# Softplus through a PSUM bank, ten of sixteen products on GpSimd, and state copies on ScalarE, in a selective-scan kernel

## What was changed

Softplus's logarithm of run r goes to the two PSUM banks of the C rows (for run 0 to the banks of Y; for run 1 it stays in SBUF), and `log1p`, `dlt` and `cumsum` read and write it there. The banks are borrowed between the last VectorE product of a run and the first of the next, so the first VectorE product of a run moves from n = 0 to n = 5, and the slots of cubic, log1p, dlt and cumsum move to n = 3, 2, 3 and 4. Ln follows directly on Square in ScalarE's order. VectorE makes 6 of the 16 products and GpSimd 10. The copy of the last state column goes from GpSimd to ScalarE, ahead of the Sigmoid that refills the slot.

```diff
--- before.py
+++ after.py
@@ -52,13 +52,14 @@
 RING = 12
 BLOCK = 4
 CRING = 6
-BY_POOL = (1, 3, 4, 6, 8, 10, 11, 13, 15)
-BY_DVE = (0, 2, 5, 7, 9, 12, 14)
+BY_POOL = (0, 1, 2, 3, 4, 7, 10, 11, 14, 15)
+BY_DVE = (5, 6, 8, 9, 12, 13)
 Y_BANK, V_BANK, C_BANK = 0, (2, 4), 6
 
 LAG, LEAD, Y_AT = 3, 3, 3
 DT_AT, DT_USED = 9, 12
-CUBIC_AT, LOG1P_AT, DLT_AT, CUMSUM_AT, UX_AT = 5, 5, 6, 7, 13
+FIRST_CUBIC_AT, FIRST_LOG1P_AT, FIRST_DLT_AT, FIRST_CUMSUM_AT = 5, 5, 6, 7
+CUBIC_AT, LOG1P_AT, DLT_AT, CUMSUM_AT, UX_AT = 3, 2, 3, 4, 13
 LN_1E12 = 27.631021115928547
 CUB_SCALE = 3 ** -0.5
 LOG_MARGIN = 6e-8
@@ -155,6 +156,18 @@
         def two_banks(bank):
 
             return PS[:, bank:bank + 2, :].rearrange("p a n -> p (a n)")[:, 0:PC]
+
+        def log_at(r):
+
+            return two_banks(Y_BANK) if r == 0 else u(TL, PC) if r == 1 else two_banks(C_BANK)
+
+        def in_c_bank(r):
+
+            return 2 <= r < RUNS
+
+        def slot(r, first, later):
+
+            return first if r == 0 else later
 
         def piece_at(r):
 
@@ -455,7 +468,7 @@
                     pool.wait_ge(g_ready.sem, g_ready.at(b, t + 1))
                     nc.gpsimd.tensor_tensor(ring(G, t), ring(G, t), u(UX[r % 2], PC), ALU.mult)\
                         .then_inc(gu_ready.sem, 1)
-                    if r + 1 < RUNS and n == CUBIC_AT:
+                    if r + 1 < RUNS and n == slot(r, FIRST_CUBIC_AT, CUBIC_AT):
                         cubic(r + 1)
                     if r + 1 < RUNS and n == UX_AT:
                         dlt_x(r + 1)
@@ -463,10 +476,6 @@
                 def after_scan(t):
 
                     r, n = divmod(t, NSTATE)
-                    if carries(t):
-                        alone(pool, (scanned, scanned.at(b, t + 1)))
-                        last = G[t % RING] + (0 if r // 3 % 2 else PC - 1)
-                        nc.gpsimd.tensor_copy(CARRY[:, n:n + 1], U[:, last:last + 1]).then_inc(carried.sem, 1)
                     if n in BY_POOL:
 
                         turn, k = divmod(by_pool(t), CRING)
@@ -612,7 +621,9 @@
 
                 def softplus_ln(r):
                     act.wait_ge(sp_exp.sem, sp_exp.at(b, r + 1))
-                    f(u(TL, PC), u(CS[r % 2], PC), ACT.Ln, bias=small(ONE, 128)).then_inc(sp_ln.sem, 1)
+                    if in_c_bank(r):
+                        act.wait_ge(*product(b, (r - 2) * NSTATE + BY_DVE[-1]))
+                    f(log_at(r), u(CS[r % 2], PC), ACT.Ln, bias=small(ONE, 128)).then_inc(sp_ln.sem, 1)
 
 
 
@@ -661,7 +672,12 @@
                         if t >= RING:
                             act.wait_ge(*product(b, t - RING))
                             if carries(t - RING):
-                                act.wait_ge(*saved(b, t - RING))
+                                old = t - RING
+                                m = old % NSTATE
+                                last = G[old % RING] + (0 if old // NSTATE // 3 % 2 else PC - 1)
+                                act.wait_ge(scanned.sem, scanned.at(b, old + 1))
+                                f(CARRY[:, m:m + 1], U[:, last:last + 1], ACT.Copy).then_inc(carried.sem, 1)
+                                act.wait_ge(*saved(b, old))
                         f(ring(G, t), u(CS[r % 2], PC), ACT.Sigmoid, scale=NA[:, k:k + 1], bias=small(LNC, 128))\
                             .then_inc(g_ready.sem, 1)
 
@@ -670,8 +686,6 @@
                     for block_no in range(NSTATE // BLOCK):
                         parts = (guard, decay) if block_no % 2 == 0 else (decay, guard)
                         for part in parts:
-                            if ahead and block_no == 2 and part == decay:
-                                softplus_ln(r + 1)
                             if r == 0 and block_no == 1 and part == decay:
                                 act.wait_ge(pbc_in.sem, pbc_in.at(b))
                             for n in range(block_no * BLOCK, (block_no + 1) * BLOCK):
@@ -683,6 +697,7 @@
                             if ahead and block_no == 1 and part == decay:
                                 softplus_exp(r + 1)
                                 softplus_square(r + 1)
+                                softplus_ln(r + 1)
 
 
                 act.wait_ge(y_out.sem, y_out.at(b))
@@ -924,7 +939,7 @@
                 broadcast(0, 0, 0, V_BANK[0], b_full)
                 broadcast(0, 1, 0, V_BANK[1], b_full)
                 pe.wait_ge(dt_sb.sem, dt_sb.at(b, 2))
-                broadcast(0, 0, 1, C_BANK, c_full)
+                broadcast(0, BY_DVE[0], 1, C_BANK, c_full)
 
                 def add_y(t):
 
@@ -951,6 +966,10 @@
                         broadcast(*divmod(t + 2, NSTATE), 0, V_BANK[t % 2], b_full)
                     if t >= LAG:
                         add_y(t - LAG)
+                    if n == CUMSUM_AT and in_c_bank(r + 1):
+
+                        pe.wait_ge(cs_ready.sem, cs_ready.at(b, r + 2))
+                        broadcast(r, BY_DVE[0], 1, C_BANK, c_full)
                     if n in BY_DVE:
 
                         pe.wait_ge(*product(b, t))
@@ -958,7 +977,7 @@
                         r1, k1 = divmod(after, len(BY_DVE))
                         if dt_here and n == DT_AT:
                             dt_product(r + 2)
-                        elif r1 < RUNS:
+                        elif r1 < RUNS and not (k1 == 0 and in_c_bank(r1 + 1)):
                             broadcast(r1, BY_DVE[k1], 1, C_BANK, c_full)
                 for t in range(PIECES - LAG, PIECES):
                     add_y(t)
@@ -1154,22 +1173,22 @@
                 def log1p(r):
                     dve.wait_ge(sp_cubic.sem, sp_cubic.at(b, r + 1))
                     dve.wait_ge(sp_ln.sem, sp_ln.at(b, r + 1))
-                    v.scalar_tensor_tensor(out=u(TL, PC), in0=u(TL, PC), scalar=LOG_MARGIN, in1=u(TW, PC),
+                    v.scalar_tensor_tensor(out=log_at(r), in0=log_at(r), scalar=LOG_MARGIN, in1=u(TW, PC),
                                            op0=ALU.add, op1=ALU.min).then_inc(sp_log1p.sem, 1)
 
                 def dlt(r):
                     dve.wait_ge(sp_log1p.sem, sp_log1p.at(b, r + 1))
-                    v.scalar_tensor_tensor(out=u(DL[r % 2], PC), in0=u(DL[r % 2], PC), scalar=0.0, in1=u(TL, PC),
+                    v.scalar_tensor_tensor(out=u(DL[r % 2], PC), in0=u(DL[r % 2], PC), scalar=0.0, in1=log_at(r),
                                            op0=ALU.max, op1=ALU.add).then_inc(dlt_ready.sem, 1)
 
                 def cumsum(r):
                     q, i = divmod(r, 3)
                     dve.wait_ge(dlt_ready.sem, dlt_ready.at(b, r + 1))
-                    d, o = u(DL[r % 2], PC), u(CS[r % 2], PC)
+                    d, least, o = u(DL[r % 2], PC), log_at(r), u(CS[r % 2], PC)
                     if q % 2:
-                        d, o = d[:, ::-1], o[:, ::-1]
+                        d, least, o = d[:, ::-1], least[:, ::-1], o[:, ::-1]
                     last = CS[(r + 1) % 2] + (0 if q % 2 else PC - 1)
-                    v.tensor_tensor_scan(o, d, d, U[:, last:last + 1] if i else 0.0, ALU.add, ALU.max)\
+                    v.tensor_tensor_scan(o, d, least, U[:, last:last + 1] if i else 0.0, ALU.add, ALU.max)\
                         .then_inc(cs_ready.sem, 1)
 
                 def y_run(r):
@@ -1218,11 +1237,11 @@
                             dve.wait_ge(scanned.sem, scanned.at(b, t + 1))
                             dve.wait_ge(c_full.sem, c_full.at(b, by_dve(t) + 1))
                             v.tensor_tensor(ak, gk, two_banks(C_BANK), ALU.mult).then_inc(ch_dve.sem, 1)
-                        if r + 1 < RUNS and n == LOG1P_AT:
+                        if r + 1 < RUNS and n == slot(r, FIRST_LOG1P_AT, LOG1P_AT):
                             log1p(r + 1)
-                        if r + 1 < RUNS and n == DLT_AT:
+                        if r + 1 < RUNS and n == slot(r, FIRST_DLT_AT, DLT_AT):
                             dlt(r + 1)
-                        if r + 1 < RUNS and n == CUMSUM_AT:
+                        if r + 1 < RUNS and n == slot(r, FIRST_CUMSUM_AT, CUMSUM_AT):
                             cumsum(r + 1)
                 y_run(RUNS - 1)
 

```

## The program it belongs to

```python
dlt = jnp.einsum('bkrl,kdr->bkdl', dlt, dt_proj_w) + dt_proj_b[None, :, :, None]
dlt = jax.nn.softplus(dlt)
dA = dlt[..., None] * A_log[None, :, :, None, :]
phi = jnp.exp(-jnp.cumsum(dA, axis=3))
dbx = dlt[..., None] * jnp.swapaxes(b, 2, 3)[:, :, None] * xs[..., None]
h = phi * jnp.cumsum(dbx / (phi + 1e-12), axis=3)
y = jnp.einsum('bkdln,bknl->bkdl', h, c) + Ds[None, :, :, None]
```

## Where the time went without the edit

| | us |
|---|---|
| measured, median of 3 (lowest to highest) | 5653.98 (5653.42 to 5655.51) |
| profiled execution, its own time | 5637.09 |
| its span | 5635.3 |
| TensorE busy | 3916.7 (70%) |
| VectorE busy | 4635.3 (82%) |
| ScalarE busy | 3475.3 (62%) |
| GpSimd busy | 3869.0 (69%) |
| VectorE busy in 400 to 500 us | 99.02 of 100 |
| GpSimd busy in 400 to 500 us | 92.93 of 100 |
| ScalarE busy in 400 to 500 us | 73.33 of 100 |
| `cumsum` (L1172), mean of one in 400 to 1100 us | 1.985 |

### One profiled run, no edit

One profiled execution on the slowest core, in us unless ns is written; L12 is line 12 of the kernel. 1 busy time (PEld: TensorE's weight loads), 2 busy tenths in 40 slices (PEclk: granted clock), 3 DMA queues, 4 the chain that ended last, 5 costly groups with the idle time before them and its releaser, 6 DMA issues.

```text
span 5635.3 us, 52661 instructions
## 1 busy us (share of the span) xinstructions
PE 3916.7 (70%) x12696; PEld 1865.5 (33%) x12696; DVE 4635.3 (82%) x3901; ACT 3475.3 (62%) x3784; POOL 3869.0 (69%) x2948
## 2 busy tenths in 40 slices
PE   7766666667876666666787666666678766666667
PEld 4322222224532222222453222222245322222324
DVE  4599999984459999998445999999844599999984
ACT  4577777742457777774245777777424577777742
POOL 2299989870229998987022999898702399989870
PEclk9898989899789898989978989898997898989899
DMA  0122212110012112211001212221100121212210
GB/s 23 44 65 65 65 62 68 62 45 9 7 44 68 62 65 65 65 62 45 9 7 44 68 62 65 64 66 62 45 13 4 47 65 62 67 63 65 65 42 7
DMA packets 108686, 279.09 MB, mean 50 GB/s; under 512 B 21892, under 2 KB 21892, under 8 KB 107236
## 3 DMA queue, kind: packets, MB, share of 16 engines
q1 hardware_dynamic: 107908, 271.91, 15.8%
q10 hardware_dynamic: 448, 3.54, 0.2%
HBM read 262.39 MB, written 5.90 MB: 48 GB/s over the span
## 4 chain that ended last, share of the span: by engine, by line
DVE 34%; issue 31%; PE 28%; ACT 4%; POOL 2%; DVEq 1%; DMA 0%; ACTq 0%; POOLq 0%; SPq 0%
PE psum L746 14%; DVE work L1210 14%; DVE psum L1196 9%; PE psum L936 5%; DVE work L1157 3%; DVE work L1172 2%; PE psum L809 2%; DVE work L1220 1%; POOL work L456 1%; PE psum L918 1%; PE psum L793 1%; PE psum L901 1%; PE psum L880 1%; PE psum L828 1%; PE psum L873 1%
## 5 line engine op out<-in xcount | busy, mean ns | idle before, releaser
L456 POOL TENSOR_TENSOR work<-work 128x768 f32<-128x768 f32 x1152 | 2149.7, 1872 | 55.6 <-ACT work L665 55.6
L936 PE MATMUL psum<-work,packed_weights 128*128 128x512 f32 (+1 forms) x4608 | 1922.6, 545 | 94.1 <-DVE work L1181 46.9
L918 PE MATMUL psum<-b_c_split_rows,state_selectors 96*128 96x512 bf16 x3312 | 896.2, 356 | 1327.0 <-DVE work L1210 1253.7
L656 ACT ACTIVATE work<-work,neg_a 128x768 f32<-128x768 f32 x1152 | 1026.0, 930 | 1016.2 <-PE psum L936 1013.0
L1210 DVE TENSOR_TENSOR_SCAN work<-work,small,psum 128x768 f32<-128x768 f32 x768 | 1388.4, 1808 | 43.2 <-DVE psum L1196 1.9
L475 POOL TENSOR_TENSOR work<-work,c_rows_spread 128x768 f32<-128x768 f32 x648 | 1176.5, 1816 | 117.2 <-DVE work L1210 113.8
L936 PEld LDWEIGHTS psum<-work,packed_weights 128*128 128x128 f32 x4608 | 883.0, 213 | 929.1 <-issue 814.6
L1196 DVE TENSOR_TENSOR psum<-work,psum 128x768 f32<-128x768 f32 x1152 | 1083.5, 941 | 45.1 <-POOL work L456 38.8
L665 ACT ACTIVATE work<-work,small,neg_a 128x768 f32<-128x768 f32 x1152 | 1077.6, 1017 | 6.0 <-POOL small L469 2.3
L918 PEld LDWEIGHTS psum<-b_c_split_rows,state_selectors 96*128 96x128 bf16 x3312 | 222.7, 102 | 1947.1 <-DVE work L1210 1688.2
L1210 DVE TENSOR_TENSOR_SCAN work<-work,psum 128x768 f32<-128x768 f32 x384 | 671.1, 1748 | 7.5 <-ACT work L656 1.8
(11 more groups left out here) (140 smaller groups left out, 3741.6 us busy)
## 6 DMA issues: line engine op xcount, KB each, us to landing
c_rows_spread<-c_rows SPq DMA_DIRECT2D x1296, 192.0 KB, 3.3
b_c_split_rows<-work SPq DMA_DIRECT2D x48, 144.0 KB, 3.6
scan_input<-in_x SPq DMA_DIRECT2D x4, 864.0 KB, 6.4
out<-work ACTq DMA_DIRECT2D x4, 864.0 KB, 4.9
c_rows<-dt_and_c_rows SPq DMA_DIRECT2D x4, 576.0 KB, 5.0
work<-in_xpw SPq DMA_DIRECT2D x4, 258.0 KB, 2.7
packed_weights<-in_pack SPq DMA_DIRECT2D x1, 979.5 KB
b_c_split_rows<-in_masks SPq DMA_DIRECT2D x4, 236.2 KB
```

Source lines behind the costliest of these rows:

```text
L456: nc.gpsimd.tensor_tensor(ring(G, t), ring(G, t), u(UX[r % 2], PC), ALU.mult)\
L656: f(ring(A, t), u(DL[r % 2], PC), ACT.Exp, scale=NA[:, k:k + 1]).then_inc(a_ready.sem, 1)
L918: last = mm(PS[:, bank + c0 // 512, 0:cw], spread, PBC[:, 2 * which + s, at + c0:at + c0 + cw], start=True, stop=True)
L936: last = mm(PS[:, Y_BANK + c0 // 512, 0:cw], ident, ring(A, t)[:, c0:c0 + cw], start=(n == 0), stop=(n == NSTATE - 1), skip_group_check=True)
```

## Measured

Run time went down by 4.3%.

The changed kernel takes 5409.02 us (median of 4 runs, 5397.17 to 5410.25) against 5653.7 us before. The ratio is 0.9568, with a 95% interval of 0.9547 to 0.9589: 245 us less. The profiled execution took 5408.54 us, its span is 5406.7 us.

A forecast was written before the change was run, and what follows sets the result against it. VectorE was taken as the scan's bound, GpSimd becoming the second. Softplus 190 us plus one product 68 us gave 258 us; less 30 to 40 us for waits, about 222 us gained: 5432 us, from 5385 to 5500.

The forecast's parts named there:

- Step 1: In the scan VectorE is the bound, with almost no idle time; a run takes it about 55 us, over 72 runs.
- Step 2: Logarithm in PSUM makes VectorE's log1p, dlt and cumsum cheaper by 2.97 us in 64 of 72 runs, 190 us.
- Step 3: VectorE makes one product of 0.94 us less in every run, 68 us gained.
- Step 4: 30 to 40 us taken off for waits: GpSimd as second bound, and Ln's table loads ahead of ScalarE's guard of n = 4.
- Step 5: Small copies leave GpSimd, whose 51 to 52 us a run then stand against VectorE's new 51 to 52 us.
- The way to the other side: In-order chain ScalarE guard, GpSimd multiply, VectorE stalls some 4 us each run; all gain lost, near 5670 us; slower 0.04.

## Looking back

### Why the prediction was right in its sum and wrong in some of its steps

The forecast was 5432 us in a range of 5385 to 5500; measured were 5409.02 us, 245 us less than before where 222 were forecast.

**The main cause.** VectorE sets the pace of the scan, and in each run of 16 states it stood waiting inside three softplus operations whose operands were all in SBUF, until a GpSimd multiply that had begun earlier was through. log1p, dlt and cumsum took 2.52, 2.09 and 1.99 us, 6.60 us in a run. In the changed kernel they take 0.96, 0.95 and 1.79, 3.69 us. The difference of 2.91 us in 64 of the 72 runs is 186 of the 245 us. Added up over all 72 runs, the three took 475 us before and 275 after, 200 of the 229 us by which the two profiled executions differ (5637.09 and 5408.54 us). The changed kernel bears it out in itself: the logarithm of run 1 stays in SBUF, and there log1p took 2.59 and cumsum 2.61 us in the first image; dlt, which met GpSimd at a better moment, took 0.95. That GpSimd is what they waited for was shown from both sides: the same log1p took 0.95 us in the kernel before where GpSimd was idle, and with GpSimd's multiplies cut from 768 to 64 columns and VectorE's code untouched, the three took 0.95, 0.98 and 1.79 us and the kernel 5417.98 us. The Trainium skill, SBUF — State Buffer, section "Who interferes with whom", has this as a rule: a VectorE instruction with two SBUF inputs contends with a GpSimd instruction that reads SBUF, and the one issued first blocks the other. The trace agrees: a GpSimd multiply behind a softplus operation took 2.52 us instead of 1.81, and a log1p that came within 0.6 us of the start of a GpSimd multiply 2.12 us or more instead of 0.95. It adds something: the wait could outlast one GpSimd instruction, as a log1p of 4.34 us beside multiplies of 1.8 us shows.

One part at a time, the way from before to after was, by the medians: the new order alone 99 us, the logarithm in PSUM 108, one product from VectorE to GpSimd 35, the copies to ScalarE none. The traces allow the same for the four scans alone, each from the start of its first state scan to the end of its last. They took 3995.5 us together before, then 3893.2, 3791.2, 3742.3 and 3765.7 us: 102, 102 and 49 us less, and 23 more for the copies.

**Step 1, VectorE is the bound before and after: right.** In 700 us of the scan after the change it was idle for 11 us. A run fell from 54.1, 54.2 and 57.9 us in turn to 52.2, 52.0 and 51.3.

**Step 2, the PSUM operand brings the 190 us: the sum was right, the cause was two things.** I had taken the softplus gain as the price of the operand's place. Measured one at a time it has two halves. With only the new order (products from n = 5 on, log1p, dlt and cumsum at n = 2, 3 and 4, the logarithm still in SBUF) the kernel took 5547.86 us, 99 us less than the 5646.84 us before, since the three operations met GpSimd at better moments and took 5.18 us together instead of 6.60. With the logarithm in PSUM as well it took 5439.57 us, another 108 us less. Taking PSUM away from the full change lost 103 us (5512.07 us), where I had expected 188: I had priced the removal by the waits of the old order.

**Step 3, one product less on VectorE, 68 us: too large.** In two kernels that both have the logarithm in PSUM and the copies on GpSimd, 7 products on VectorE gave 5439.57 us and 6 gave 5404.27 us: 35 us. Part of the gap is that VectorE's next instruction starts 0.86 us after a product's start, and not 0.94, which makes it 62 us. The four scans of the two traces differ by 49 us, 3791.2 against 3742.3. The stages outside the scans, which this edit does not touch, took 1640 and 1662 us, and so the whole shows less; TensorE's mean granted clock was a little lower there, 0.87 against 0.89 of full speed ahead of the first scan. What made that difference was not tested. Inside the scans VectorE's idle time grew by 7 us, from 79 to 86, which leaves some 6 of the 62 us unexplained.

**Step 4, 30 to 40 us off for waits on GpSimd and ScalarE: about right in size, but the waits came mainly once in each image.** In steady state there were none: between 400 and 1100 us GpSimd's G multiply never waited for ScalarE's guard, and VectorE never for GpSimd. In the first run of each image the wait came as forecast. The first image of the changed kernel (L626 is Ln, L681 the guard, L469 the G multiply, L1215 VectorE's multiply by B; in brackets the idle time before an instruction and what ended it):

```profile
264.46 1.28 ACT L626 ACT_TABLE_LOAD   x1
265.76 0.94 ACT L626 ACTIVATE work<-work,small 128x768 f32<-128x768 f32 x1
266.71 1.28 ACT L681 ACT_TABLE_LOAD   x1
...
269.11 1.81 POOL L469 TENSOR_TENSOR work<-work 128x768 f32<-128x768 f32 x1 [9.87 <-ACT work L681]
...
270.96 0.96 DVE L1215 TENSOR_TENSOR psum<-work,psum 128x768 f32<-128x768 f32 x1 [5.90 <-POOL work L469]
```

Ln with one of its two table loads puts this guard off by 2.25 us (264.46 to 266.71), and VectorE comes to it sooner by the two products that it no longer makes at n = 0 and 2. It waits 5.9 us there, against at most 2.2 us at one place before. The idle time of VectorE over the four scans, added up from the gaps between its instructions, rose from 70 to 104 us, 34 us more, and 23 of them lie in the four first runs. The extra work on ScalarE was less than the forecast's 4 us a run: against the kernel with the copies on GpSimd, ScalarE was busy for 36 us more in the first image's 18 runs, 2 us in a run.

With the deduction the sum was 222 us, and the four scans of the profiled executions took 230 us less. Of the 245 us of the medians, 17 are there because the profiled execution of the kernel before, 5637.09 us, was that much below its median.

**Step 5, the copies of the state on ScalarE: no gain.** I had GpSimd and VectorE level and took the copies' move as part of what keeps GpSimd from being the bound. With the copies back on GpSimd the kernel took 5404.27 us against 5409.02, with overlapping intervals, and its four scans were 23 us shorter. GpSimd then had 9 us of idle time in 700, and VectorE did not wait for it in that stretch. It was full, but in time.

**The way to the other side**, a stall of some 4 us in each run along guard, G multiply and VectorE, came once in each image (the 5.9 us above) and in no later run: in the first image VectorE was idle for 1 us or less in each of them. Its price was loosely added: 4 us in 72 runs are 288 us, which from the 258 us of gain ends near 5684 us and not 5670.

What stays open: why a log1p that came 0.16 us after the start of a GpSimd multiply was passed over by the next multiply too (4.34 us), where one that came 0.52 us after got in behind the first (2.12 us). The moment of arrival alone does not decide it: in the same kernel a dlt that came 0.18 us after the start of a multiply got in behind that one (2.44 us), and in the kernel with the new order alone so did a log1p that came 0.11 us after (2.53 us). The traces show the pattern and not its reason.

### What to carry to other kernels

Where VectorE is full and GpSimd busy, look for VectorE instructions with all tensor operands in SBUF whose mean is above that of the same shape with a PSUM operand, or above their own time where GpSimd is idle: here 2.5 against 0.95 us. Putting one operand in a PSUM bank that is free for the moment removed the wait in each of the 64 runs (108 us here). If none is free, the slot in the order can help too (99 us here), but the gain holds only for that order, and an experiment that puts the operand back measures the wait of the new order, not of the old. A load that is moved off an engine that is full but not waited for, like the state copies, brought nothing here. And a trace window in the middle of a loop does not show its first pass: here that is where most of the new waits were.

### What the runs showed of the hardware that I had not expected

The wait of a VectorE instruction behind GpSimd is not limited to one GpSimd instruction. In the first image of the kernel before, six of the 18 log1p took 4.27 to 6.56 us. The 6.56 us one began with 0.22 us left of a multiply, and three more multiplies and two small copies went ahead of it, 0.95 us being its own time:

```profile
325.44 6.56 DVE L1157 SCALAR_TENSOR_TENSOR work<-work 128x768 f32<-128x768 f32 x1
```

It also works against the small ones. In the kernel with the new order alone, the copy of one column by GpSimd, 0.18 us by itself, took 1.64 us behind cumsum:

```profile
598.97 2.77 DVE L1190 TENSOR_TENSOR_SCAN work<-work 128x768 f32<-128x768 f32 x1
600.08 1.64 POOL L482 COPY small<-work 128x1 f32<-128x1 f32 x1
```
